# Wavelet layer by linearity: the pyramid of the raw images, and only the upper left quarter of the layer's result

**Profile.** One profiled execution on the slowest core, in us unless ns is written; L12 is line 12 of the kernel. 1 busy time (PEld: TensorE's weight loads), 2 busy tenths in 40 slices (PEclk: granted clock), 3 DMA queues, 4 the chain that ended last, 5 costly groups with the idle time before them and its releaser, 6 DMA issues.

```text
span 751.1 us, 17844 instructions; the slowest of 8 cores (745.0 to 751.1 us)
## 1 busy us (share of the span) xinstructions
PE 609.5 (81%) x6940; PEld 286.8 (38%) x6940; DVE 614.1 (82%) x1110; ACT 466.3 (62%) x827; POOL 313.4 (42%) x425
## 2 busy tenths in 40 slices
PE   1888458789888745783899999999978989988985
PEld 0344345233333115421444544445433333433332
DVE  1676516999998468564899999999989999999993
ACT  0333502269997866383555555555549898998987
POOL 0000100121231110000344554455449999999997
PEclk9999867999999877677999999999999999999998
DMA  8999441033349992996134776864335655655653
GB/s 228 285 290 314 139 150 48 0 113 112 113 152 298 299 301 75 210 204 189 43 95 107 186 174 171 201 157 132 93 80 169 188 180 178 185 173 183 182 169 130
DMA packets 97444, 125.73 MB, mean 167 GB/s; under 512 B 8656, under 2 KB 75984, under 8 KB 97232
## 3 DMA queue, kind: packets, MB, share of 16 engines
q1 hardware_dynamic: 97168, 124.59, 58.8%
q10 hardware_dynamic: 192, 0.00, 0.0%
HBM read 71.73 MB, written 51.91 MB: 165 GB/s over the span
## 4 chain that ended last, share of the span: by engine, by line
DVE 30%; ACT 10%; issue 5%; PE 5%; DMA 1%; POOL 1%; DVEq 0%; SPq 0%; POOLq 0%; ACTq 0%
DVE s_ncx L1633 12%; DVE s_dx L1643 10%; DVE s_carry L1621 7%; ACT modes L1809 5%; PE ps L1746 5%; ACT s_cu L1795 4%; ACT modes L1807 1%; DMA out<-modes 1%; POOL modes L1685 0%; DVEq L124 0%; PE ps L1732 0%; POOL s_u L1679 0%; PE ps L1738 0%; DMA images<-modes 0%; POOLq L1545 0%
## 5 line engine op out<-in xcount | busy, mean ns | idle before, releaser
L1679 POOL TENSOR_TENSOR s_u<-s_carry,images 128x256 f32<-128x256 f32 x224 | 163.4, 729 | 94.0 <-DVE s_carry L1621 91.4
L1643 DVE TENSOR_TENSOR_SCAN s_dx<-ps,s_ncx 128x255 f32<-128x255 f32 x256 | 160.9, 668 | 0.1
L1633 DVE TENSOR_TENSOR_SCAN s_ncx<-ps,images 128x512 f32<-128x512 f32 x112 | 135.7, 1212 | 0.0
L1795 ACT ACTIVATE s_cu<-s_u 128x512 f32<-128x512 f32 x127 | 80.0, 630 | 57.5 <-POOL s_u L1679 55.8
L1621 DVE SCALAR_TENSOR_TENSOR s_carry<-s_u,ps 128x256 f32<-128x256 f32 x253 | 99.4, 393 | 4.2 <-POOL s_u L1679 3.9
L1746 PE MATMUL ps<-s_cu,conv_w 64*64 64x256 f32 x1024 | 84.7, 401 | 21.2 <-ACT s_cu L1795 20.3
L1685 POOL TENSOR_TENSOR modes<-modes,images 128x256 f32<-128x256 f32 x112 | 81.7, 730 | 5.1 <-ACT modes L1821 1.6
L1746 PE MATMUL ps<-s_ncx,conv_w 64*64 64x256 f32 x1024 | 79.2, 379 | 0.6 <-ACT modes L1805 0.4
L1746 PE MATMUL ps<-s_dx,conv_w 64*64 64x256 f32 x1024 | 78.9, 378 | 0.0
L398 DVE SCALAR_TENSOR_TENSOR a_junk<-images 128x1024 f32<-128x1024 f32 x32 | 39.2, 1225 | 31.4 <-DMA images<-in_x 30.6
L1809 ACT ACTIVATE modes<-ps,conv_b 64x256 f32<-64x256 f32 x128 | 60.0, 469 | 1.6
(11 more groups left out here) (204 smaller groups left out, 1019.9 us busy)
## 6 DMA issues: line engine op xcount, KB each, us to landing
images<-in_x SPq DMA_DIRECT2D x16, 1024.0 KB, 14.4
s_x<-images SPq DMA_DIRECT2D x16, 1024.0 KB, 7.1
out<-modes SPq DMA_DIRECT2D x64, 256.0 KB, 2.1
images<-s_part SPq DMA_DIRECT2D x61, 256.0 KB, 2.9
images<-s_x SPq DMA_DIRECT2D x56, 256.0 KB, 6.1
s_part<-modes SPq DMA_DIRECT2D x61, 128.0 KB, 2.1
s_part<-modes SPq DMA_DIRECT2D x122, 64.0 KB, 2.5
images<-in_L_real SPq DMA_DIRECT2D x8, 512.0 KB, 9.8
```

Of the source, the lines that this page charges most:

```text
L1633: nc.vector.tensor_tensor_scan(line(m, ncx[i][:].rearrange("p r w -> p (r w)")), line(m, pg.ps[:, H_GATES[m % 2]]), line(m, xs[tile_of(m)] ...
L1643: op = nc.vector.tensor_tensor_scan(line(m, dx[i][:, r, 1:W]), line(m, pg.ps[:, H_GATES[m % 2], r * W:(r + 1) * W][:, body]), line(m, ncx[ ...
L1679: op = nc.gpsimd.tensor_tensor(u[i][:, r, :], carry[at % 2][:, :], x, ALU.subtract)
L1795: op = nc.scalar.activation(cu[i][:].rearrange("p r w -> p (r w)"), u[i][:].rearrange("p r w -> p (r w)"), ACT.Relu)
```

**Old kernel.**

| what | before |
|---|---|
| time, median of 3 runs | 752.48 us (751.54 to 752.82) |
| profiled execution, its own time | 752.91 us |
| its span (slowest core) | 751.1 us; cores 745.0 to 751.1 |
| busy: TensorE, VectorE, ScalarE, GpSimd | 609.5, 614.1, 466.3, 313.4 us |
| moved by DMA | 125.73 MB, mean 167 GB/s |
| forward | 0 to 78.6 us |
| mix0 | 78.6 to 123.9 us |
| wavelet | 123.9 to 278.9 us |
| mix2 | 278.9 to 354.3 us |
| scans | 354.3 to 751.1 us |

**Reference program.**

```python
def gn(v, G=16, eps=1e-5):                      # group norm, groups of 2 channels, no affine part
    g = v.reshape(B_, G, C_ // G, H_, W_)
    return ((g - mean(g)) / sqrt(var(g) + eps)).reshape(v.shape)

def fourier(x, coeff, proj):                    # lowest 32 x 32 modes of a 256 x 256 image
    x_ft = rfftn(x, axes=(-2, -1))
    Wt = einsum('or,rabi->oabi', proj, coeff)
    out_ft[..., :32, :32] = einsum('bcij,ocij->boij', x_ft[..., :32, :32], Wt)
    return irfftn(out_ft, s=(256, 256))

def wavelet(x, levels=3):
    result = x
    for level in range(levels):                 # quarter by quarter, upper left
        sh, sw = H // 2 ** level, W // 2 ** level
        approx = conv(result[:, :, :sh, :sw], outer([.25, .5, .25]), 'SAME')
        result = result.at[:, :, :sh // 2, :sw // 2].set(approx[:, :, ::2, ::2])
    return result

x = x + fourier(gn(x), L0)        # x: (16, 32, 256, 256) float32
x = x + wavelet(gn(x))
x = x + fourier(gn(x), L2)
x = x + scans(gn(x), L3)          # four clamped linear scans (up, down, left, right), mixed by a
                                  # 32 x 128 matrix, bias, relu
```

**Modification.** With x1 = x + y (y the field of the first layer), the wavelet layer gives x2 = (1 + rs) * x1 - mean * rs outside the quarter. Here the kernel keeps the raw image x, carries the scale alpha = 1 + rs per channel to the scans and to the second mixing, and treats y by its spectrum. The pyramid of x is taken in *forward*, on arrival, and kept in R[:, u, 0, :, 128:256], in place of raw columns that are read again from the input later. The stage *wavelet* becomes *corner*: for the upper left quarter alone, y and its pyramid come from the spectra by two new tables (EC, HC), and the difference D = pyramid(x1) - x1 is scaled by rs / (1 + rs), squared, multiplied with x1 for the cross term, transformed, and added to the quarter, which alone is stored. *scans* and *mix2* read the raw images, and the quarter from its own buffer. The coefficients of both mixings are loaded into the lower halves of the images in SBUF, once those have been used.

```diff
 def phase_forward(...):                      # new work, per unit
+            # GpSimd
+                def odd1(u):
+                    pool.wait_ge(loaded[u % RING], HB * 16 * (u // RING + 1))
+                    pg.wait(pool, down_done, 2 * (u - 1))
+                    nc.gpsimd.tensor_copy(f1[u % 2][:, :, 1:2], xr[:, :, 1:2])
+                    nc.gpsimd.tensor_tensor(f1[u % 2][:, :, 2:Q1 + 1], xr[:, :, 1:W - 2:2], xr[:, :, 3:W:2], ALU.add)
+                # odd2(u): the same from f1 to f2, half as wide; odd3(u): from f2 to f3
+            # VectorE
+                for u in range(NU):
+                    dve.wait_ge(loaded[u % RING], HB * 16 * (u // RING + 1))
+                    fw.squares(u, R[:, u])
+                    if u > 0:
+                        second(u - 1)            # f2 += 2 * f1 even
+                    first(u)                     # f1 += 2 * x even, 128x2048
+                    if u > 0:
+                        third(u - 1)             # f3 += 2 * f2 even
+            # TensorE, behind fw.pe_unit_modes(pe, u - 2)
+                        pyramid(u - 2)           # rows by D1, D2, D3 into two banks
+            # ScalarE
+                def copy_down(u):
+                    act.wait_ge(fw.sq_done, fw.sq_count(u))
+                    for half in range(2):
+                        act.wait_ge(down_done, 2 * u + half + 1)
+                        nc.scalar.copy(R[:, u, 0, 4 * half:4 * half + 4, Q1:W], ...)
+            # SyncE, behind all image loads
+                for iq in range(MQ):
+                    sp.wait_ge(fw.rows_done, (iq + 1) * fw.nb)
+                    sp.wait_ge(fw.sq_done, fw.sq_count(iq))
+                    sp.wait_ge(f1_done, iq + 1)
+                    coefs.load(sp, iq)

-def phase_wavelet(pg, R, spectra, stats, stats_stored, xmodes, tot, x2, x_stored, base, coefs):
+def phase_corner(pg, R, spectra, stats, stats_stored, dmodes, tot, corner, coefs):
+            # VectorE
+                def field(u):
+                    for e in range(2):
+                        nc.vector.tensor_tensor(of_e(n1[u % 2])[:, e], bank_of(N_BANKS, e),
+                                                of_e(R[:, u, 0, :, 0:Q1])[:, e], ALU.add)
+                    for e in range(2):
+                        down = of_e(R[:, u, 0, :, Q1:W])[:, e]
+                        nc.vector.tensor_tensor(down, bank_of(D_BANKS, e), down, ALU.add)
+                def scale(u):
+                    for g in range(NG):          # 4 groups of 2 channels
+                        d = dl[u % 2][:, g * GROUP:(g + 1) * GROUP, :]
+                        op = nc.vector.tensor_scalar(d, d, stt[:, k * CU + g * GROUP, s, 5:6], None, ALU.mult)
+                def products(u):
+                    for g in range(NG):
+                        nc.vector.scalar_tensor_tensor(dve_junk[g % 2], n1[u % 2][:, cs], 2.0, dl[u % 2][:, cs],
+                                                       ALU.mult, ALU.mult, accum_out=cross[:, s, at:at + 1])
+                for u in range(NU):
+                    if u + 1 < NU:
+                        field(u + 1)
+                    scale(u)
+                    products(u)
+            # GpSimd: less(u): dl = R[.., Q1:W] - n1; then fix(u - 1): R[.., 0:Q1] += dl
+            # TensorE: columns(u), fields(u) from the spectra by EC and HC; fw.pe_rows(u) of dl, 128 rows
+            # ScalarE: copies, fw.act_rows, square(u) of dl (4 x 128x256), fw.act_turn
+            # SyncE: statistics, then all eight coefs.load for mix2, then per unit
+                    sp.dma_start(corner[s, k * CU:(k + 1) * CU].rearrange("c h w -> h c w"), R[:, u, 0, :, 0:Q1])

 class Lines:
     def load(self, sp, g):                       # a group: 4 tiles of 2 lines in each half, from the raw images
-        for r, half in itertools.product(range(RF), range(2)):
-            sp.dma_start(dst[r * (P // 2):(r + 1) * (P // 2), :, half, :], src[half, r])
+        for r in range(RF):
+            here = slice(r * (P // 2), (r + 1) * (P // 2))
+            for to, of in ((dst[here, 0, :, 0:Q1], left[r]), (dst[here, 0, :, Q1:W], src[0, r, :, :, Q1:W]),
+                           (dst[here, 1], src[1, r])):
+                sp.dma_start(to, of)

 def phase_mix(...):                             # mix2
-                        op = nc.vector.scalar_tensor_tensor(xb, xb, base.stats[:, b, 1:2], base.modes[:, b],
-                                                            ALU.mult, ALU.add)
+                        op = nc.vector.scalar_tensor_tensor(xb, D[b], prior[:, b, 2:3], xb, ALU.mult, ALU.add)
-                # result modes copied as they are (ScalarE and VectorE)
+                            nc.vector.tensor_tensor(dst, src, below, ALU.add)   # + alpha * modes of y
+                    # GpSimd, for the scans: minus = -alpha * identity
```

More of the change, by code:

```diff
@@ L87, in constant_table @@
     a3 = down(H // 4) @ a2
+    pyramid = (np.eye(H)[:Q1], a1, a2, a3)
+    put("EC", np.tile(np.concatenate([ew @ a.T for a in pyramid], 1), (2, 1)))
+    put("HC", np.tile(np.concatenate([np.concatenate([c, -s], 1).T @ a.T for a in pyramid], 1), (2, 1)))
     put("D1", rows(lines(a1.T) / 4))
@@ L379, in pe_modes_turn, with squares @@
         mm.then_inc(self.modes_turned, 1)
-    def squares(self, eng, u, x, vector=False, junks=None, groups=range(CU // GROUP), done=None):
+    def squares(self, u, x):
         nc = self.pg.nc
@@ L430, in _ @@
             def _(sp):
-                first = COL["ID"][1]
+                first, second = COL["ID"][1], COL["D3"][1]
                 sp.dma_start(pg.tab[:, 0:first], consts[:, 0:first]).then_inc(pg.tab_in, 16)
@@ L436, in _ @@
                     for hb in range(HB):
[L437 to L440, removed]
+                        sp.dma_start(R[:, u, hb], x[hb, s, k * CU:(k + 1) * CU].rearrange("c p w -> p c w")
+                                     ).then_inc(loaded[u % RING], 16)
+                    if u == 0:
+                        sp.dma_start(pg.tab[:, first:second], consts[:, first:second]).then_inc(pg.down_in, 16)
+                sp.dma_start(pg.tab[:, second:], consts[:, second:]).then_inc(pg.consts_in, 16)
+                for iq in range(MQ):
+                    sp.wait_ge(fw.rows_done, (iq + 1) * fw.nb)
+                    sp.wait_ge(fw.sq_done, fw.sq_count(iq))
+                    sp.wait_ge(f1_done, iq + 1)
                     coefs.load(sp, iq)
@@ L521, in wait, with phase_mix @@
         eng.wait_ge(self.landed[iq % self.SLOTS], 32 * (iq // self.SLOTS + 1))
[L524 to L549, removed]
+def phase_mix(pg, name, X, tot, coefs, projT, spectra, stats, st, low, lines=None, D=None, before=None,
+              corners_stored=None, gate_parts=None, mixers=None):
     nc = pg.nc
@@ L667, in _ @@
                 if lines:
[L668 to L671, removed]
+                    with nc.allow_non_contiguous_dma(reason="a word per channel"):
+                        for half in range(2):
+                            for b in range(B):
+                                r0 = (half * B + b) * C
+                                sp.dma_start(pg.alpha[r0:r0 + C, :], before[:, b, 2:3]).then_inc(pg.alpha_in, 16)
                     gates.load(sp)
@@ L678, in _ @@
                     sp.dma_start(pj[r0:r0 + C, r0:r0 + C], projT).then_inc(pj_in, 16)
-                for iq in range(SLOTS, MQ):
-                    sp.wait_ge(mix_done, iq - SLOTS + 1)
-                    coefs.load(sp, iq)
                 if lines:
-                    for stored in x_stored[1:]:
-                        sp.wait_ge(stored, HB * 16)
+                    for stored in corners_stored:
+                        sp.wait_ge(stored, NU // len(corners_stored) * 16)
                     sp.wait_ge(mix_done, MQ)
@@ L834, in _ @@
                     nc.scalar.copy(T[:, n, :], pg.ps[:, n]).then_inc(t_out, 1)
-                if lines:
-                    act.wait_ge(proj_done, 1)
-                    for dst, src in unmoved(0):
-                        nc.scalar.copy(dst, src).then_inc(s_out, 1)
-                for a in range(Q // 2):
+                for a in range(ACT_MOVES):
                     act.wait_ge(proj_done, whole + a + 1)
@@ L863, in _ @@
                         nc.scalar.copy(dst, src).then_inc(tr_out, 1)
+                if not lines:
+                    act.wait_ge(st_done, 1)
+                    for r in range(2):
+                        for b in range(B):
+                            nc.scalar.activation(*unmoved(low, r, b), ACT.Identity, scale=st[:, b, 2:3]).then_inc(low_out, 1)
                 if lines:
@@ L940, in _ @@
                 if lines:
-                    dve.wait_ge(proj_done, 2)
-                    for dst, src in unmoved(1):
-                        nc.vector.tensor_copy(dst, src).then_inc(s_out, 1)
-                for a in range(Q // 2, Q):
+                    for r in range(2):
+                        dve.wait_ge(proj_done, r + 1)
```

(129 more changed lines are left out.)

578 lines of the change are left out of this document (246 added, 332 removed).

**Outcome.** The kernel now needs 2.3% more time.

| what | before | after |
|---|---|---|
| time, median | 752.65 us (751.54 to 753.68, 4 runs) | 769.99 us (767.3 to 771.66, 4 runs) |
| ratio to before, 95% interval | | 1.0227 (1.0194 to 1.026) |
| span of the profiled execution | 751.1 us | 765.4 us |
| forward | 78.6 us | 149.3 us |
| mix0 | 45.3 us | 36.7 us |

The kernel is 2.3% slower. The differences of the stages, +70.7 - 8.6 - 56.3 + 5.2 + 3.3, add up to the 14.3 us between the two spans. So the wavelet stage gave less than was forecast and the forward stage took more than twice what was forecast for it.

The account below looks back on a forecast made before the run. The five stages don't overlap, so changes add: VectorE bounds the wavelet stage, forward filters and squares the forward stage, the DMA queue the second mixing's end. 752.5 - 88 + 25 - 12 + 6 = 683 us, range 664 to 701.

Parts of the forecast that it names:

- the wavelet stage: Wavelet stage, now corner: VectorE 6.8 us a unit with GpSimd beside it, 67 us for 155, 88 less.
- the forward stage: Forward stage: 10.2 us a unit, GpSimd's 7 us beside VectorE's 9.3; ends near 104 instead of 79, 25 us more.
- its rival: Forward filters run in series, 18.4 us a unit; stage ends near 170, kernel about 753 us; all slower outcomes 0.03.
- The first mixing: First mixing: its coefficients, waited for 13.98 us before, now load during the forward stage; 12 us less.
- The second mixing: End of second mixing, on the DMA queue: upper image lines in 48 transfers instead of 32, 6 us more (0 to 15).
- The scans: Scans stage: keeps its VectorE chain, with no term in the sum.

**Why the prediction was wrong.**

683 us was forecast and the kernel took 769.99; a gain was forecast and it became a loss. **Main cause.** VectorE and GpSimd cannot do these passes at the same time (the lockout, below), and the change gave both engines such passes in both new stages, where the forecast let them run side by side. A 128x1024 square on VectorE took 4.65 us beside GpSimd's odd sums of 3.58, where it takes 1.22 alone. With the forward squares on ScalarE, a third buffer in the filters, and the corner's two GpSimd passes on VectorE, the kernel took 715.07 us; on the same chip it took 771.4 unedited, and the kernel before the change 762.04.

**The forward stage: the step that failed most.** In each unit GpSimd sums the odd columns of three levels, VectorE adds the even ones (its three filters) and squares the images, and TensorE filters the rows (the pyramid). The stage was to grow by 25 us, at 10.2 us a unit, VectorE's 9.3 being the longest and GpSimd's 7 "beside it". (The image loads, which the forecast had pace the stage at 6.9 us a unit before the change, did so at 7.4 on average.) It grew by 70.7 us, with 15.5 us a unit from the first of VectorE's first filters (21.67) to the last (129.99). The sum of the two is what one should have written: VectorE 9.3 and GpSimd, by its undisturbed passes in the trace after, 0.2 + 3.6 + 1.9 + 1.0 = 6.7, together 16.0. But that is not the only hold. The first level's sums have two buffers, so GpSimd's odd sums of a unit also wait for the pyramid of two units back. A third buffer alone, which lets GpSimd run ahead of it, left the stage nearly where it was (147.4 us for 149.3). Moving the squares to ScalarE alone brought it to 136.0. Both brought it to 109.0. So there were two holds of nearly the same length: the lockout, 14.9 us a unit with three buffers, and a ring of third filter, pyramid on TensorE, odd sums and first filter, which with two buffers closed in 15.2 us (82.56 to 97.73) and still in 13.6 with the squares gone. The forecast saw "each waits for a pyramid" and added 0.9 us for it; a pyramid, taken as 2 us in its rival, lasted 6.5 (86.39 to 92.90). That rival, filters in series at 18.4 us a unit, came nearest: it had the two engines one after the other, but in the forward stage only, as a chain of waits and not as passes that shut each other out, and all outcomes slower than before had been given 3%. Its total of 753 us does not follow from its own terms either, which give 749. The period came out shorter than in that rival and the total still longer, since the lockout also took 32 us from the saving in the next stage.

**The wavelet stage.** It was to take 67 us at 6.8 us a unit, "with GpSimd's two passes beside it". It took 98.7, at 10.4 a unit. VectorE's own passes were even rated too long, 5.9 us for 4.8 (7.22 with two passes of 1.22 more, as measured without GpSimd), but GpSimd's, 2.34 + 2.59, came on top instead of beside. With the two passes on VectorE the stage took 83.2. Of the miss of 32 us, some 23 lie in the seven periods between VectorE's first additions of the eight units (70.3 us, 192.88 to 263.19, for 7 times 6.8). The others are start and tail, taken as 4 and 8 us: VectorE's first addition came 6.9 us into the stage, and 21.5 us lay between its last unit's addition (263.19) and the next stage, where the last unit and the tail had been given 14.8. With the two passes moved this last stretch was still 20.3 us; no run separated its parts.

**The first mixing.** 12 us were to come back from the 13.98 us wait for coefficients. The wait became 2.45 us. From the first eviction of the mixing to the last modes took 11.0 us instead of 21.2, but the statistics behind it, which now also prepare the scale and the spectrum for later, took 13.5 instead of 12.0. So the stage was 8.6 us shorter: the direction was right, the term mis-sized by 3.4.

**The second mixing.** 6 us were added for the image lines in 48 transfers. Right in kind and size: 5.2 us. The lines were issued in 38.2 us instead of 32.8, and the statistics still stood behind them in the queue, at 361.73 us.

**The scans.** They were to keep their time and took 3.3 us more. VectorE's idle time in them grew by some 3 us, 2.9 of it in four waits for gates from TensorE (the longest 1.61 us) that the earlier trace does not have; no run looked into their cause.

The earlier profile held the warning. Before the change GpSimd summed the odd columns of the second and third level too, and VectorE lost little by it (the first level's odd sums, now GpSimd's longest pass with 3.59 us, were VectorE's then, 2.28 us). The reason is what stood beside them, as VectorE's and GpSimd's timelines of the kernel before show:

```profile
151.96 4.87 DVE L1089 TENSOR_TENSOR images<-ps,images 128x512 f32<-128x512 f32 x8 [0.54 <-PE ps L1078]
...
157.88 2.45 DVE L1342 SCALAR_TENSOR_TENSOR images<-b_down,b_st,images 128x256 f32<-128x256 f32 x4
```

```profile
151.56 1.90 POOL L1229 TENSOR_TENSOR b_odd<-b_f 128x1024 f32<-128x1024 f32 x1 [6.81 <-DVE b_down L1329]
158.04 1.22 POOL L1232 TENSOR_TENSOR b_odd<-b_f 128x512 f32<-128x512 f32 x1 [4.58 <-DVE b_f L1317]
```

The pass at 151.56 lies under eight additions that read PSUM, and these take 4.87 us, 0.61 each, the same as six of them at 129.30 us with GpSimd idle (3.68 us). The pass at 158.04 lies under four passes with two SBUF inputs, and they take 2.45 us, where the same four took 1.67 with GpSimd at rest (at 254.39 us). The old order of work had placed GpSimd's longest pass under the additions from PSUM, which do not mind it; its short one cost 0.8 us a unit.

The Trainium skill states this rule in the page "SBUF — State Buffer", section "Who interferes with whom": VectorE and GpSimd share a pair of SBUF ports, a VectorE instruction with two SBUF inputs contends with a GpSimd instruction that reads SBUF, one with at most one SBUF input outside the two-port modes does not, and the one that comes second is fully blocked. The traces agree with that rule: squares 4.65 us for 1.22, additions from PSUM unchanged at 0.61. The same section names `tensor_scalar` among the operations that can take the shared pair with one input, and the scalings did, 3.23 us for 1.13.

**What to carry to other kernels.**

When work is spread over VectorE and GpSimd, add their times wherever GpSimd reads SBUF and VectorE's pass has two SBUF operands or is a plain scaling; of the passes seen here, only the additions that took one operand from PSUM kept their time beside GpSimd. Squares with a running sum are a good thing to give to ScalarE, and a short GpSimd pass may be cheaper on the loaded VectorE. When a unit's time is held by two things at once, undo both before either is called innocent: in the forward stage the edits gave 1.9 and 13.3 us alone, 40.3 together.

**What the runs showed of the hardware.**

- VectorE's square and GpSimd's odd sums did not slow each other in part: the one that began later lasted its own time plus what was left of the other's, almost all of it (4.65 = 1.22 + 3.43, beside a pass of 3.58; on GpSimd 3.02, beside a VectorE pass of 2.28, for 1.04 alone).
- Scalings, with one image in SBUF as input and a factor per partition, are shut out as well as passes with two: four of 0.28 us took 3.23 us beside one GpSimd pass of 2.34 us, for 1.13 alone.
- The forward squares took 1.06 us on ScalarE, plus 0.19 to read the sum, and 1.22 plus 0.08 on VectorE when alone. ScalarE's lay between 1.06 and 1.09 us in all 32, whatever GpSimd did.
- Eight additions of 128x512 with one operand in PSUM and one in SBUF took 4.87 us with a GpSimd pass of 1.90 us beside them, 0.61 each, the same as six with GpSimd idle (3.68 us).
